# Float32r bias product of 24 rows and a gate projection of four products in an attention and mixture-of-experts kernel

**Profiler page.** One profiled execution on the slowest core, in us unless ns is written; L12 is line 12 of the kernel. 1 busy time (PEld: TensorE's weight loads), 2 busy tenths in 40 slices (PEclk: granted clock), 3 DMA queues, 4 the chain that ended last, 5 costly groups with the idle time before them and its releaser, 6 DMA issues. The chain is left out here.

```text
span 3331.3 us, 59099 instructions
## 1 busy us (share of the span) xinstructions
PE 3209.5 (96%) x19072; PEld 1791.1 (54%) x19072; DVE 2690.4 (81%) x8349; ACT 1888.8 (57%) x4257; POOL 1212.4 (36%) x1418
## 2 busy tenths in 40 slices
PE   5789999999999999999999999999999999999987
PEld 2234555555555555555555555555555555555555
DVE  5777878888888888878888888888888888888734
ACT  2266556565655656556565655656565565655540
POOL 4153424343242443424344342434334243431110
PEclk8699999999999999999999999999999999999987
DMA  6344324333432434344233433333343243334000
GB/s 139 57 68 74 63 56 73 62 66 64 80 59 53 75 56 73 58 78 63 50 76 57 83 58 70 66 56 69 62 80 63 55 71 65 67 64 63 2 26 13
DMA packets 174789, 210.97 MB, mean 63 GB/s; under 512 B 25992, under 2 KB 124560, under 8 KB 174224
## 3 DMA queue, kind: packets, MB, share of 16 engines
q1 hardware_dynamic: 173056, 202.98, 34.9%
q10 hardware_dynamic: 1424, 4.21, 0.3%
HBM read 138.43 MB, written 67.11 MB: 62 GB/s over the span
## 5 line engine op out<-in xcount | busy, mean ns | idle before, releaser
L642 ACT ACTIVATE weights<-scores 128x512 f32<-128x512 f32 (+3 forms) x3072 | 1336.3, 494 | 959.8 <-PE scores L963 950.7
L760 DVE CUSTOM_DVE_ANT_0 bank<-bank,far_q 128x128 f32<-128x128 f32 (+3 forms) x2048 | 962.6, 513 | 222.0 <-PE bank L947 208.1
L947 PE MATMUL bank<-k_stack,q_stack 96*128 96x512 bf16 (+3 forms) x3072 | 811.8, 336 | 36.8 <-DVE maxima L763 9.6
L963 PE MATMUL scores<-q_stack,k_stack 99*128 99x512 bf16 (+3 forms) x3072 | 825.3, 330 | 11.0 <-ACT weights L642 7.3
L559 POOL TENSOR_SCALAR_AFFINE_SELECT weights<-weights 128x512 f32<-128x512 f32 x512 | 326.3, 638 | 1296.4 <-ACT weights L642 1296.3
L763 DVE TENSOR_REDUCE maxima<-bank 128x1 f32<-128x512 f32 x1024 | 645.0, 682 | 75.8 <-PE bank L947 73.4
L985 PE MATMUL attend<-weights,values 128*32 128x512 f32 (+3 forms) x6144 | 582.3, 494 | 1.0 <-POOL weights L559 0.9
L963 PEld LDWEIGHTS scores<-q_stack,k_stack 99*128 99x128 bf16 x3072 | 280.8, 98 | 419.0 <-ACT weights L642 155.3
L947 PEld LDWEIGHTS bank<-k_stack,q_stack 96*128 96x128 bf16 x3072 | 278.9, 99 | 413.8 <-issue 162.4
L890 PE MATMUL bank<-wexp_hi,zT_hi 128*128 128x512 f32 x1024 | 389.4, 462 | 0.1
L864 DVE SCALAR_TENSOR_TENSOR z<-bank,gates,z 128x256 f32<-128x256 f32 x512 | 247.2, 483 | 142.3 <-PE bank L890 135.3
(11 more groups left out here) (105 smaller groups left out, 3299.7 us busy)
## 6 DMA issues: line engine op xcount, KB each, us to landing
parts_scratch<-parts SPq DMA_DIRECT2D x128, 384.0 KB, 2.5
q_stack<-parts_scratch SPq DMA_DIRECT2D x384, 128.0 KB, 7.2
k_stack<-parts_scratch SPq DMA_DIRECT2D x384, 128.0 KB, 7.8
x_in<-in_x SPq DMA_DIRECT2D x64, 256.0 KB, 2.9
z<-in_x SPq DMA_DIRECT2D x32, 512.0 KB, 4.6
out<-z SPq DMA_DIRECT2D x32, 512.0 KB, 2.9
q_stack<-maxrow SPq DMA_DIRECT2D x192, 8.0 KB, 2.6
z<-in_w_exp ACTq DMA_DIRECT2D x1, 1024.0 KB, 14.3
```

What stands on the lines that cost most here:

```text
L642: act.activation(weights[:, n % NW, hh, c0:CH], st[(QUAD * n + hh) % NS][:, c0:CH], ACT.Exp, scale=DH ** -0.5).then_inc(S["weights_ready"], 1)
L760: dve.tensor_tensor_reduce(out=b[:, 0:w], in0=b[:, 0:w], in1=far_q[:, CH - w:CH], scale=1.0, scalar=-SENTINEL, op0=ALU.add, op1=ALU.max, a ...
L947: pe.matmul(b[:, 0:w], q_stack[0:ROWS, n, hh, qt * P:(qt + 1) * P], k_stack[0:ROWS, n, hh, kc * CH:kc * CH + w], start=True, stop=True).th ...
L963: pe.matmul(st[(QUAD * n + hh) % NS][:, c0:CH], k_stack[0:MROWS, s, hh, kb * P:(kb + 1) * P], q_stack[0:MROWS, s, hh, qc * CH + c0:(qc + 1 ...
```

**Timings so far.**

| what | value |
|---|---|
| median of 3 runs | 3325.67 us (3320.12 to 3330.49) |
| the profiled execution, its own time | 3333.02 us |
| span of its trace | 3331.3 us |
| mean granted TensorE clock | 0.969 of full speed |
| busy: PE, DVE, ACT, POOL | 3209.5, 2690.4, 1888.8, 1212.4 us |
| as shares of the span | 96%, 81%, 57%, 36% |

**Reference program.**

```python
x = layernorm(x + attention(x, W_qkv, W_o))
gate = softmax(x @ Wg + bg)                          # (b, s, 8)
topk_vals, topk_idx = top_k(gate, 2)
gate_sparse = einsum('bsk,bske->bse', topk_vals, one_hot(topk_idx, 8))
gate_sparse = gate_sparse / sum(gate_sparse, -1)
y = einsum('bsi,eoi->bseo', x, We) + be[None, None]  # be: (8, 256)
x = layernorm(x + einsum('bseo,bse->bso', y, gate_sparse))
```

**Change tried.** GL: the rounded part and the remainder of the gate's weights lie side by side in one set of 128 columns (0 to 7 and 8 to 15), so four products replace six; the product of remainder with remainder is now contained. GLT adds the two halves by a constant matrix of 16 rows. GB splits the gates into 24 columns (rounded, remainder, whole value in float32r). BE is one float32r product per tile with 24 rows of contraction in place of a float32 product with 8 rows. The bias is loaded three times and split once at the start. maxrow, maxrow_err and logitsT share a tile, and gates and picked are one tile. ORDER is unchanged.

```diff
-W_LOADS = 7
+W_LOADS = 9
-    "YT": 1, "WO": 2, "N2": 1, "MT": 2, "GA": 3, "GB": 4, "MOE": 1,
+    "YT": 1, "WO": 2, "N2": 1, "MT": 2, "GA": 3, "GB": 6, "MOE": 1,
...
-        wgate_hi = sb("wgate_hi", [P, KT, P], F32R)
-        wgate_lo = sb("wgate_lo", [P, KT, P], F32R)
+        wgate_parts = sb("wgate_parts", [P, KT, P], F32R)
+        both = sb("both", [P, NE])
...
-        narrow = sb("narrow", [P, CH + D])
-        logitsT = narrow[0:NE, 0:CH]
-        gatesT, bexp = narrow[32:32 + NE, 0:CH], narrow[32:32 + NE, CH:CH + D]
+        narrow = sb("narrow", [P, CH + D], F32R)
+        logitsT = lowrows[32:32 + 2 * NE, :]
+        gatesT, bexp = narrow[32:32 + NR, 0:CH], narrow[32:32 + NR, CH:CH + D]
...
-        gates = sb("gates", [P, 4, NE])
+        gates = picked
+        gates_parts = sb("gates_parts", [P, 4, NR], F32R)
...
-                    act.activation(logitsT[:, :], b[0:NE, :], ACT.Identity, bias=bgate[0:NE, :]).then_inc(fr, 1)
+                    act.activation(logitsT[:, :], b[0:2 * NE, :], ACT.Identity, bias=bgate[0:2 * NE, :]).then_inc(fr, 1)
...
-                    act.activation(gatesT[:, :], b[0:NE, :], ACT.Copy).then_inc(fr, 1)
+                    act.activation(gatesT[:, :], b[0:NR, :], ACT.Copy).then_inc(fr, 1)
...
+            dve.wait_ge(S["w_loaded"], W_LOADS * DMA)
+            dve.tensor_tensor(both[32:32 + 2 * NE, :], ident[32:32 + 2 * NE, 32:32 + NE],
+                              ident[32:32 + 2 * NE, 32 + NE:32 + 2 * NE], ALU.add)
+            dve.tensor_copy(bias_hi, bias_raw).then_inc(S["bias_split"], 1)
...
-                    dve.tensor_tensor(gates[:, :, :], picked[:, :, :],
-                                      gate_sum[:, 1].unsqueeze(2).to_broadcast([P, 4, NE]), ALU.mult) \
-                        .then_inc(S["gates_ready"], 1)
+                    link(c, step, dve.tensor_tensor(gates[:, :, :], picked[:, :, :],
+                                      gate_sum[:, 1].unsqueeze(2).to_broadcast([P, 4, NE]), ALU.mult))
+                    link(c, step, dve.tensor_copy(gates_parts[:, :, 0:NE], gates[:, :, :]))
+                    dve.tensor_copy(gates_parts[:, :, 2 * NE:], gates[:, :, :])
+                    dve.tensor_tensor(gates_parts[:, :, NE:2 * NE], gates[:, :, :], gates_parts[:, :, 0:NE].bitcast(F32),
+                                      ALU.subtract).then_inc(S["gates_ready"], 1)
...
-                    split_matmul(b[:, :], lambda i, kt: (wgate_hi, wgate_lo)[i][:, kt],
-                                 lambda j, kt: (zT_hi, zT_lo)[j][:, kt]).then_inc(fu, 1)
+                    for i, zT in enumerate((zT_hi, zT_lo)):
+                        for kt in range(KT):
+                            last = pe.matmul(b[:, :], wgate_parts[:, kt], zT[:, kt], start=i + kt == 0, stop=i + kt == KT)
+                    last.then_inc(fu, 1)
...
-                        last = pe.matmul(b[:, t * NE:(t + 1) * NE], logitsT[:, t * P:(t + 1) * P], ident[0:NE, 0:NE],
+                        last = pe.matmul(b[:, t * NE:(t + 1) * NE], logitsT[:, t * P:(t + 1) * P], both[32:32 + 2 * NE, :],
                                          start=True, stop=True)
...
-                        last = pe.transpose(b[0:NE, t * P:(t + 1) * P], gates[:, t], ident[:, :])
+                        last = pe.transpose(b[0:NR, t * P:(t + 1) * P], gates_parts[:, t].bitcast(F32), ident[:, :])
...
-                        last = pe.matmul(b[:, tt * D:(tt + 1) * D], gatesT[:, t * P:(t + 1) * P], bexp[:, :],
+                        last = pe.matmul(b[:, tt * D:(tt + 1) * D], gatesT[:, t * P:(t + 1) * P], bexp,
                                          start=True, stop=True)
```

More of the change, by code:

```diff
@@ L21 @@
 NE = 8
+NR = 3 * NE
 TILES = T // P
@@ L75, in diagonal @@
     return kb * P >= qc * CH
-PE_WORK = {"XT": 2, "QK": 8, "VP": 8, "ST": 1, "PV": 4, "YT": 2, "HT": 2, "WO": 8, "ZT": 2, "GL": 6, "GLT": 1,
+PE_WORK = {"XT": 2, "QK": 8, "VP": 8, "ST": 1, "PV": 4, "YT": 2, "HT": 2, "WO": 8, "ZT": 2, "GL": 4, "GLT": 1,
            "GT": 2, "BE": 4, "MOE": 6, "MT": 1}
@@ L365, in attention_moe_kernel @@
         maxima_hi = sb("maxima_hi", [P, 2, QUAD * TILES // 2])
-        maxrow = sb("maxrow", [QUAD * TILES, 3, P], BF16)
-        maxrow_err = sb("maxrow_err", [QUAD * TILES, P])
         weights = sb("weights", [P, NW, QUAD, CH])
@@ L383, in attention_moe_kernel @@
         zT_lo = sb("zT_lo", [P, KT, CH], F32R)
-        narrow = sb("narrow", [P, CH + D])
-        logitsT = narrow[0:NE, 0:CH]
-        gatesT, bexp = narrow[32:32 + NE, 0:CH], narrow[32:32 + NE, CH:CH + D]
+        lowrows = sb("lowrows", [P, CH])
+        maxrow_err = lowrows[0:QUAD * TILES, 0:P]
+        maxrow = lowrows[0:QUAD * TILES, P:P + 3 * P // 2].bitcast(BF16).rearrange("p (a q) -> p a q", a=3)
+        narrow = sb("narrow", [P, CH + D], F32R)
+        logitsT = lowrows[32:32 + 2 * NE, :]
+        gatesT, bexp = narrow[32:32 + NR, 0:CH], narrow[32:32 + NR, CH:CH + D]
+        bias_raw, bias_hi = head_out[64:64 + NR, 0:D], narrow[64:64 + NR, 0:D]
         logits = sb("logits", [P, 4, 2 * NE])
@@ L401, in attention_moe_kernel @@
         names = [*COUNTED, "link", "rest_ready", "parts_ready", "turning", "sp_waits", "pool_waits", "dve_waits",
-                 "zeroed", "zeroed_v", "const_v", "const_p", "ident_ready", "w_loaded", "we_loaded", "hi_split", "w_split"]
+                 "zeroed", "zeroed_v", "bias_zeroed", "bias_split", "const_v", "const_p", "ident_ready", "w_loaded", "we_loaded", "hi_split", "w_split"]
         names += [f"{n}{i}" for n in ("stack", "maxrow") for i in range(SLOTS)]
@@ L695, in _ @@
                              (wgate[:, :, :], w_gate.rearrange("(k p) n -> p k n", p=P)),
-                             (bexp[:, :], b_exp),
-                             (bgate[0:NE, :], b_gate.rearrange("(n o) -> n o", o=1))):
+                             *((bias_raw[NE * i:NE * (i + 1), :], b_exp) for i in range(3))):
                 act.dma_start(dst, src).then_inc(S["w_loaded"], DMA)
+            act.wait_ge(S["bias_zeroed"], 1)
+            act.dma_start(bgate[0:NE, :], b_gate.rearrange("(n o) -> n o", o=1)).then_inc(S["w_loaded"], DMA)
             act.wait_ge(S["w_loaded"], W_LOADS * DMA)
@@ L717, in hold @@
                 dve.sem_inc(S["dve_waits"], 1)
-            dve.memset(wgate_hi[:, :, :].bitcast(F32), 0.0).then_inc(S["zeroed_v"], 1)
-            dve.memset(wgate_lo[:, :, :].bitcast(F32), 0.0).then_inc(S["zeroed_v"], 1)
+            dve.memset(bgate[:, :], 0.0).then_inc(S["bias_zeroed"], 1)
+            dve.memset(wgate_parts[:, :, :].bitcast(F32), 0.0).then_inc(S["zeroed_v"], 1)
             dve.memset(logits[:, :, NE:], SENTINEL).then_inc(S["const_v"], 1)
@@ L726, in _ @@
             dve.wait_ge(S["ident_ready"], 1)
-            dve.wait_ge(S["zeroed_v"], 2)
+            dve.wait_ge(S["zeroed_v"], 1)
             dve.wait_ge(S["const_v"], CONST_V)
+            dve.wait_ge(S["w_loaded"], W_LOADS * DMA)
+            dve.tensor_tensor(both[32:32 + 2 * NE, :], ident[32:32 + 2 * NE, 32:32 + NE],
+                              ident[32:32 + 2 * NE, 32 + NE:32 + 2 * NE], ALU.add)
+            dve.tensor_copy(bias_hi, bias_raw).then_inc(S["bias_split"], 1)
+            dve.wait_ge(S["bias_split"], 1)
+            dve.tensor_tensor(bexp, bias_raw, bias_hi.bitcast(F32), ALU.subtract).then_inc(S["bias_split"], 1)
+            dve.wait_ge(S["bias_split"], 2)
+            dve.tensor_copy(bexp[0:2 * NE], bias_hi[0:2 * NE]).then_inc(S["bias_split"], 1)
+            dve.wait_ge(S["bias_split"], 3)
             def split_weights():
@@ L736, in split_weights @@
                     dve.tensor_copy(wexp_hi[:, kt], w).then_inc(S["hi_split"], 1)
-                    dve.tensor_copy(wgate_hi[:, kt, 0:NE], wgate[:, kt]).then_inc(S["hi_split"], 1)
+                    dve.tensor_copy(wgate_parts[:, kt, 0:NE], wgate[:, kt]).then_inc(S["hi_split"], 1)
                 dve.wait_ge(S["hi_split"], 2 * KT)
@@ L741, in split_weights @@
                     dve.tensor_tensor(wexp_lo[:, kt], w, wexp_hi[:, kt].bitcast(F32), ALU.subtract)
-                    last = dve.tensor_tensor(wgate_lo[:, kt, 0:NE], wgate[:, kt], wgate_hi[:, kt, 0:NE].bitcast(F32),
-                                             ALU.subtract)
+                    last = dve.tensor_tensor(wgate_parts[:, kt, NE:2 * NE], wgate[:, kt],
+                                             wgate_parts[:, kt, 0:NE].bitcast(F32), ALU.subtract)
                 last.then_inc(S["w_split"], 1)
```

**After the run.** The kernel now needs 1.8% less time.

| | before | after |
|---|---|---|
| median of 6 runs each | 3326.97 us | 3268.31 us |
| lowest to highest | 3320.12 to 3330.49 | 3265.49 to 3269.43 |
| span of the traced execution | 3331.3 us | 3267.7 us |
| mean granted TensorE clock in it | 0.969 | 0.977 |

The ratio is 0.9819, 95% interval [0.9809, 0.9829]: 58.7 us come off. The forecast was 3279 us, in a range of 3262 to 3302.

A forecast was written before the change was run, and what follows sets the result against it. TensorE, busy 203.23 of 204 us in the steady turns, was taken to set the pace. The sum 3325.7 - 15 (logits) - 43 (bias) + 11 (gates) + 1 (start) gave about 3280; predicted 3279 us, range 3262 to 3302.

The forecast's parts named there:

- The logits: Gate's logits on TensorE: two fewer products of 0.233 us each in each of 32 groups give back 15 us.
- The bias: Bias products on TensorE: 59 us of float32 instructions become 16 us of float32r ones, so 43 us come off.
- the estimate of 0.12 us per float32r product: Bias on TensorE: four float32r instructions of 256 columns per group at 0.12 us each, 16 us in all.
- what the change takes off TensorE should come off the span: Steady turns: TensorE, busy 203.23 of 204 us, sets the pace, so its savings shorten the span unless a new wait opens.
- The wait at the gates: Before the gates' transposes: three more VectorE operations leave TensorE idle 0.3 to 0.4 us per group, about 11 us.
- the 0.6 us of added work: VectorE before the gates are ready: three more small operations, 0.15 to 0.2 us each with their waits, about 0.6 us.
- the slack of 0.32 us: Kernel before: gates end at 1530.39 and their transposes start at 1530.71; this slack does not cover the added 0.6 us.
- The 0.47 us by which TensorE was to come earlier: At the gates: TensorE arrives earlier by the 0.47 us saved at the logits, which counts toward its expected idle time.
- 1 at the start: Start of the kernel: it gets about 1 us longer.

**Why the time fell by 59 us: what was foreseen and what was not.**

The change takes 58.7 us off (3326.97 to 3268.31). The time lay inside the forecast range, 11 us below the forecast of 3279 us, but two terms of its sum were off in opposite directions.

**The main cause, two parts.** The larger, about 37 us, is shorter work on TensorE, the engine that sets the pace, less new waits: 16 us by the logits in four products less the added work on the gates, 20 us by the float32r bias product. The other, 22 us, is TensorE's clock. With 16 idle rows added to the float32 bias product of the kernel before, and not one TensorE instruction shorter, the time falls from 3327.0 to 3305.1 us (ratio 0.9938, 95% interval 0.9924 to 0.9951); the float32r and logits changes then bring it to 3268.3.

**The clock was missed.** The forecast had no term for it. In the traced execution of the kernel before, the clock falls to its lower level (1.2 GHz) for 3.4 us, 18 times in the steady turns, always 1.9 to 2.8 us behind the start of a group's float32 bias products of 8 rows, and with TensorE busy for 4.92 to 5.00 of the 5 us before it. Two drops lengthen a turn from 195.4 to about 198 us, so one costs about 1.35 us, and 18 of them some 24 us, against the 22 measured. The kernel after has none in its turns. The PEclk digits of the page could not show it, as they are 9 in all the turns before and after alike; but the window of one turn had a granted clock of 0.99, where the kernel after has 1.00, and this 0.01 was where to look. The drops need both things that the change removed: with 24 rows the float32 product brings none, in the kernel before and in the kernel after, and with 8 rows the short float32r product brings none. Of the four kinds tried, only the float32 product of 8 rows, 1.9 us for the eight instructions, brings them. That holds for this kernel's surroundings; where between 8 and 24 rows it turns was not tried, and whether the length (0.7 or 1.9 us) or the float32 of the long product counts is open, as the two were changed together. The Trainium skill, page "TensorE: Matmul & The Clock Gate", Part 1, has the clock set by how busy TensorE has recently been, at 1.2 or 2.4 GHz. The two levels agree with this trace (0.66 over 5 us, by a fall of 3.4 us to one half). For the fall the measurement decides: here the clock fell behind 5 us in which the profile calls TensorE busy for 5.00 of 5.00, so the busy time of the profile does not foretell it.

**The logits: right in size.** The forecast was 0.233 us for each of two products less per group, 15 us in all. From the logits to the transposes behind them a group takes 0.35 to 0.47 us less. With the two products put back into the kernel after, it takes 3279.9 us, 11.6 more, and a turn 0.9 us more, as forecast. With the logits alone changed in the kernel before, undisturbed turns go from 195.3 to 193.9 us, 1.4 and not 0.93; the extra 0.45 us stays unexplained.

**The bias: right on TensorE, wrong on the span.** The forecast was 1.85 us per group falling to about 0.5, and 43 us "off the span, unless it opens a new wait". The products do fall from 1.92 to 0.72 us per group up to the next step (the estimate of 0.12 us per float32r product was a little low: the first and the fourth start 0.46 us apart, 0.15 us each). But read as float32 at 24 rows, all else kept, the kernel takes 3288.65 us, so the shorter product is worth 20 us and not 43. In each first group the saving is lost whole: VectorE is in the chain of the row maxima (one operation of 1.38 us) and begins to empty the bias banks 2.7 us after the first bias product starts, float32 or float32r. Of the 1.2 us by which TensorE is earlier, 0.8 go in two waits for it (0.54 and 0.26 us), and 0.4 before the first expert product without a wait that the trace names. In each second group 1.09 us come through. The step that failed is "what the change takes off TensorE should come off the span": the forecast looked for the new wait at the gates and not behind the bias. Of the 20 us, some 16 are 1.1 us in each of 15 turns, and the rest falls in the last two groups, which run at half clock (from the start of the first bias product to that of the last 3.1 us with float32, 0.8 with float32r).

**The wait at the gates: right in kind, a little large.** The forecast was 0.3 to 0.4 us of idle time per group from three added VectorE operations, 11 us in all. Measured from the transposes of the logits to those of the gates it is 0.27 us in the first group and 0.23 in the second, 8 us in all. That is the 0.6 us of added work less the slack of 0.32 us. The 0.47 us by which TensorE was to come earlier hardly counted, as the gates are worked out from the logits, and so their chain on VectorE starts earlier too; over a whole turn about 0.3 us of it remains (193.9 against 194.2 us), some 5 us.

**Added up.** Forecast: -15 - 43 + 12 = -46 us, the 12 being 11 at the gates and 1 at the start. Measured between kernels without drops: 3305.1 to 3268.3, -37 us. The clock: -22 us. So an overrated saving of TensorE time was more than made good by a term that the sum did not have; that the time was inside the range is partly luck. The 37 us are two steps: from 3305.1 to 3288.65 us with the logits and the work on the gates changed and the bias product still float32 (-16), and from there to 3268.3 with float32r (-20). The first agrees with 15 turns of 1.4 us for the logits less 5 us at the gates. How much the logits are worth depends on what else was changed: 1.4 us per turn in the kernel before, 0.9 in the kernel after. The 1 us for a longer start could not be told: the first bias product starts between 345.1 and 346.8 us in the eight traces, in no order of the changes.

**What to carry to other kernels.**

Where the bottleneck engine is TensorE and its mean granted clock in a steady stretch is 0.98 or 0.99 rather than 1.00, cut the stretch into windows of 5 us and look at what runs just ahead of each drop: here a long float32 product with 8 rows of contraction, whose cure was 16 rows that add nothing, worth 22 us. And a saving on a pacing engine passes through only as far as the next consumer can take it: for each shortened step ask when the bank behind it is emptied, because in one of two groups here 1.2 us vanished at once, 0.8 of them in waits for VectorE.

**What the runs showed of the hardware beyond what was expected.**

- The rows of contraction don't show in a product's time: float32 bias products of 8 and of 24 rows both have 67.2 us of busy time for 256 instructions, float32r ones of 8 and of 24 rows take the kernel to 3268.65 and 3268.31 us. The Trainium skill, page "TensorE: Matmul & The Clock Gate", says under "LDWEIGHTS (loading the stationary operand)" that the columns set the time of a weight load and not the rows; the runs agree (loads of 8 and of 24 rows both take 193 ns here), and for the product it is so too. The rows do show in the clock.
- Whether a group is hit depends on timing as well. The same float32 products of 8 rows brought 18 drops in the traced kernel before, 7 in the kernel after and 4 with the logits alone changed, and in the kernel before some turns have two drops and others, with the same steps, none. The spread of the kernel before fits this: its run at a mean clock of 0.974 took 3320.05 us, that at 0.969 3329.53 us. What decides it was not settled.
- A float32 product of 256 columns takes 0.46 us (two instructions, of which eight in a row start 0.23 us apart), a float32r one of the same columns 0.15 us (four in a row start 0.15 us apart), a factor of 3.
